# Cross-attention and feed-forward: unrolled pairs of batches instead of blocks of four, GELU read from PSUM

## The chip, the cores and the metric

The kernel runs on one core of a Trainium2 chip. The metric is the device time of one execution in microseconds; of several runs the median stands. All times inside the kernel come from one profiled execution.

## What is computed

16 batches of 128 tokens with 512 features go through one transformer block with cross-attention. The reference, cut to its core:

```python
def xattn(q, k, v, Wq, Wk, Wv, Wfc, bfc):       # 32 heads of 16, 8 groups of keys/values
    qh = (q @ Wq.T).reshape(N, S, 32, 16).transpose(0, 2, 1, 3)
    kh, vh = ...                                 # (k @ Wk.T), (v @ Wv.T): 8 groups, repeated 4 times
    attn = softmax(einsum('bhqd,bhkd->bhqk', qh, kh) / 4)
    out = einsum('bhqk,bhkd->bhqd', attn, vh).transpose(0, 2, 1, 3).reshape(N, S, 512)
    return out @ Wfc.T + bfc
def ffn(x, w_gating, w_linear):                  # hidden 2048, operands fp8 e4m3, results bf16
    return qdot(gelu(qdot(x, w_gating[0])) * qdot(x, w_gating[1]), w_linear)
x = x + xattn(layernorm(x), ctx, ctx, Wq, Wk, Wv, Wfc, bfc)
x = x + ffn(layernorm(x), w_gating, w_linear)
```

## The kernel before

The order of every engine's work is written out by hand, with semaphores between the engines. Work goes in four blocks of four batches (`NB = 4`, 512 tokens). The middle blocks are two rounds of one hardware loop (`Fori`), the first and the last block are written out. One block `t` has three stretches on TensorE (PE):

- **Projections**: values (`project_v`), queries (`project_q`, four groups) and the turned x of the new block, between which the last batch of block `t - 1` gets its output projection. Each fp32 operand is split in a high and a low part, so a product is three matmuls (`three`). ScalarE (ACT) copies the high part out of PSUM, VectorE (DVE) subtracts it to give the low part. The SP queue then moves keys and queries into stacked tiles `ks`, `qs` (`stack_k`, `stack_q`, twelve DMAs each).
- **Feed-forward of block t - 1**: 16 steps `u`. `up_gate` and `up_ff` are four fp8 matmuls of 512 columns each, into the banks G[0] and G[1]; ACT's `up_out` copies gate and ff to bf16 and applies GELU to the bf16 gate; DVE multiplies (`product`) and clamps to fp8 (`act_fp8`). Beside them run score matmuls of block `t`, of which DVE takes the maxima.
- **Slots**: one slot `n` for each of the 32 tiles (batch, group). `scores_t` gives the transposed scores, with the negated maxima as extra rows (`negated`, `turn_max`, `max_rows`, `stack_max`); ACT takes the exponential twice, as fp32 `p32` and fp16 `phi` (`weights`); GpSimd (POOL) subtracts to give `plo` (`weights_lo`); three slots later (`LAG`) PE weighs the values (`weigh_values`), and DVE sums and divides (`sums`, `divide`). In the same slots run the down projection of block `t - 1` (`down`), the remaining scores, output projection, residual and second norm of each batch, and the turned x and keys of block `t + 1`.

The weights come in 29 chunks of 512 KB (0 keys and values, 1 and 2 queries, 3 and 4 output projection, 5 to 20 gate and ff, 21 to 28 down). Those from 5 on are clamped and converted to fp8 by DVE (`weight_fp8`), most of them in the queries and slots of block 0. After the last block comes a tail with only feed-forward work: `last_up_step`, `last_down`, `down_out` (ACT copies the result to bf16 `y`), `finish` (DVE adds it) and `store`.

Of the kernel before, what the change touches and what calls it, by code (L numbers as in the profile page):

```python
# [20 lines left out]
NB = 4  # L21
TOK = NB * SEQ
BLOCKS = BATCHES // NB
# [7 lines left out]
NEG, QUARTER = -1.0, HD ** -0.5  # L31
# [3 lines left out]
PBUF = LAG + 1  # L35
VPARTS = 3
VW = VPARTS * HD + 1
UHEADS = 2 * HPG
USES = HEADS // UHEADS
CHUNK = 1024  # L40
MAX_ROWS = 4
SROWS = 96


W_KV, W_Q, W_FC, W_GATE, W_LIN = 0, 1, 3, 5, 5 + HT
CHUNKS = W_LIN + HT // 2


LIN_PIECES_FIRST = [(0, 5), (5, 10), (10, 11), (11, 12), (12, 15), (15, 16), (16, 16), (16, 16)]
LIN_PIECES = [(0, 0), (0, 1), (1, 4), (4, 6), (6, 9), (9, 12), (12, 16), (16, 16)]  # L50


W_PLACES = 6
W_PLACES_LATE = (0, 1, 4)
W_SLOTS = 15
W_LAG = 5

W_BEFORE_MOVES = [(W_PLACES, 9), (9, 11), (11, W_SLOTS)]
W_AT_QUERY = [(5, 6), (6, 8), (8, 9), (9, 11)]
SLOTS = TILES + LAG + 1  # L60
K_MOVES = PAIRS * 3
Q_MOVES = 3

SCORE_ORDER = {
    True: [b_s for pair in range(PAIRS - 1) for b_s in ((0, 2 * pair), (0, 2 * pair + 1), (1, 2 * pair))]
    + [(0, GROUPS - 2), (0, GROUPS - 1), (1, GROUPS - 2)] + [(1, s) for s in range(1, GROUPS, 2)]
    + [(b, s) for b in range(2, NB) for s in range(GROUPS)],
    False: [(b, s) for b in range(NB) for s in range(GROUPS)],  # L70
}
BESIDE = {
    True: {0: 2, 1: 1, 2: 2, 3: 1, 4: 2, 5: 1, 6: 2, 7: 1, 8: 2, 9: 2, 10: 2},
    False: {4: 2, 5: 2, 6: 2, 7: 2, 10: 2, 11: 2, 12: 2, 13: 2, 14: 1, 15: 3},
}
IN_SLOT = {
    True: {0: 1, 2: 1, 3: 1, 6: 1, 7: 2, 8: 1, 9: 1, 10: 2, 12: 1, 13: 1, 15: 1, 16: 1},
    False: {1: 1, 2: 1, 3: 1, 5: 1, 6: 1, 7: 1, 9: 1, 10: 1, 11: 1, 12: 1, 13: 1, 15: 1},
}


MAX_BESIDE = {True: 8, False: 9}
NEGATED_IN_SLOT = {True: {7: 2, 16: 3}, False: {6: 2, 15: 3}}
MAX_IN_SLOT = {True: {3: 1, 12: 2, 17: 3}, False: {1: 1, 9: 2, 17: 3}}


def score_table(first):

    order, n, beside, in_slot, before = SCORE_ORDER[first], 0, {}, {}, {}
    for u in range(HT):  # L90
        if u == MAX_BESIDE[first]:
            before[0] = n
        k = BESIDE[first].get(u, 0)
        beside[u] = order[n:n + k]
        n += k
    for slot in range(TILES):
        if slot in MAX_IN_SLOT[first]:
            before[MAX_IN_SLOT[first][slot]] = n
        k = IN_SLOT[first].get(slot, 0)
        in_slot[slot] = order[n:n + k]  # L100
        n += k
    assert n == TILES
    return beside, in_slot, before


SCORES = {first: score_table(first) for first in (True, False)}

LAST_STEPS = ([(u, 0, 2) for u in range(3)] + [(u, 0, 3) for u in range(3, 7)]
              + [(u, 2, NB) for u in range(3)] + [(u, 3, NB) for u in range(3, 7)]
              + [(u, 0, NB) for u in range(7, HT)])  # L110

LAST_TURN_OUT, LAST_X2, LAST_PROJECT_OUT, LAST_RESIDUAL, LAST_NORM2, LAST_X2_2 = 1, 2, 2, 2, 3, 5
LAST_LIN = [(0, HT - 3), (HT - 3, HT)]

TURN_OUT, OUT_PARTS = 13, 14
PROJECT_OUT = {16: (0, 1), 17: (1, 2), 19: (2, 3), 20: (3, 4)}
RESIDUAL, NORM2, TURN_X2 = 20, 23, 24

DOWN_OUT, FINISH = 6, 8

CONTEXT_IN_SLOT = {True: {11: 0, 18: 1, 19: 2, 23: 3}, False: {16: 0, 18: 1, 19: 2, 23: 3}}
STATS_IN_SLOT = {True: {18: 0, 25: 1, 26: 2, 27: 3}, False: {23: 0, 25: 1, 26: 2, 29: 3}}
K_SLOT = TILES


def xattn_ffn_kernel(nc, x_d, ctx_d, w_d, bfc_d, out_d):

    ctx = ExitStack()
    with ctx:
# [21 lines left out]
        ident = sb("ident", [P, P], F32)  # L156
        max_sel = sb("max_sel", [P, 2, P], F32)
        half_neg = sb("half_neg", [P, NB], F32)

        stage, act8 = shared([("stage", [P, 2, CHUNK], F32)], [("act8", [P, HT, TOK], FP8)])
        stage2 = sb("stage2", [P, CHUNK], F32)
        xin = sb("xin", [P, NB, D], F32)
        x1 = sb("x1", [P, NB, D], F32)
        xn2 = sb("xn2", [P, D], F32)

        cin, khl = shared([("cin", [P, KT, TOK], F32)], [("khl", [P, 2, 2, TOK], F32R)])

        cq = sb("cq", [P, 2, KT, TOK], F32R)  # L170
        xT, p32, phi, plo = shared(
            [("xT", [P, 2, KT, TOK], F32R)],
            [("p32", [P, PBUF, TOK], F32), ("phi", [P, PBUF, TOK], F16), ("plo", [P, PBUF, TOK], F16)])
        parity = sb("parity", [P, 2], F32)
        spare = sb("spare", [P, 1], F32)
        xn, qs = shared([("xn", [P, NB, D], F32)], [("qs", [P, PAIRS, HPG, TOK], F32R)])
        ks = sb("ks", [P, PAIRS, 2, TOK], F32R)
        vt = sb("vt", [P, NB, GROUPS, VW], BF16)
        vhalf, vsum, vrest, gate, ff, prod = shared(
            [("vhalf", [P, NB, P], F32), ("vsum", [P, NB, P], F32), ("vrest", [P, NB, P], F32)],  # L180
            [("gate", [P, 2, TOK], BF16), ("ff", [P, 2, TOK], BF16), ("prod", [P, 2, TOK], BF16)])
        mx = sb("mx", [P, 2, 2, PAIRS, HPG], F32)
        mneg = sb("mneg", [P, P], F32R)
        mrow = sb("mrow", [64, 2, P], F32R)
        osum = sb("osum", [P, 2, P], F32)
        orec = sb("orec", [P, 2, UHEADS], F32)
        ao = sb("ao", [P, D], F32)
        stage3, aoT = shared([("stage3", [P, CHUNK], F32)], [("aoT", [P, 2, KT, P], F32R)])
        x2T = sb("x2T", [P, KT, TOK], FP8)
        y = sb("y", [P, D], BF16)  # L190
# [4 lines left out]
        bn2 = sb("bn2", [P, 6], F32)  # L195
        mv2 = sb("mv2", [P, 2], F32)
        var2 = sb("var2", [P, 1], F32)
        rstd2 = sb("rstd2", [P, 1], F32)
# [4 lines left out]
        x_bank = [T[0], G[0], A[1], T[1]]  # L203
        k_bank = A[0]
        x2_bank = [A[1], A[1], T[0], G[1]]
        last_x2_bank = [None, None, T[0], T[1]]
        last_up = [(A[0], A[1]), (G[0], O[0])]


        x_in = [sem(f"x_in{b}") for b in range(NB)]  # L210
        x1_in = [sem(f"x1_in{b}") for b in range(NB)]
        c_in = sem("c_in")
        w_in = [sem(f"w_in{i}") for i in range(W_PLACES)]
        b_in = sem("b_in")
# [1100 lines left out]
```

## Time and profile before

| | us |
|---|---|
| median of three runs | 534.07 (532.03 to 534.3) |
| span of the profiled execution | 530.9 |
| PE, DVE, ACT, POOL busy in it | 456.3, 388.4, 324.8, 207.8 |

The span runs from the first to the last instruction; the runs' times also hold what lies around it, and no time of its own is recorded for the profiled execution. Busy time of PE contains the pipeline latency of its matmuls, so start-to-start times say more about a stream than durations do.

### The profile page before, as it was taken

What the parts mean: (1) busy time and instruction counts of PE and PEld (TensorE: products, weight loads), DVE (VectorE), ACT (ScalarE), POOL (GpSimd) and SP (SyncE); (2) the same over time, 40 slices, a digit from 0 to 9 for tenths busy, and PEclk for the clock granted to TensorE, in tenths of its full rate; (3) what the DMA queues carried; (4) which work ended last, traced back from release to release, by engine and by line L of the source; (5) the groups of instructions that cost most, each with busy time, mean ns of one, the idle gap of its engine ahead of it and who ended that gap; (6) DMA issues with size and microseconds to landing.
All of it is one profiled execution on the core that took longest, in us unless ns stands there. A gap on an engine that the chain in (4) does not pass through costs nothing.

```text
span 530.9 us, 9268 instructions
## 1 busy us (share of the span) xinstructions
PE 456.3 (86%) x3000; PEld 302.1 (57%) x3000; DVE 388.4 (73%) x765; ACT 324.8 (61%) x639; POOL 207.8 (39%) x196
## 2 busy tenths in 40 slices
PE   3945597679997998898997998898998979989997
PEld 2834475457854565557853555567744646656643
DVE  5945889899635878999536879999546887777541
ACT  4550265564355896883465796883475786875971
POOL 2200376675200057983300067982300076981000
PEclk9985556778999998999999998999998997999999
DMA  8899834440537301113346401114264001110002
GB/s 305 278 230 222 317 140 148 136 158 6 115 80 159 140 25 44 44 41 79 79 99 138 161 2 42 42 40 99 61 136 104 4 4 43 46 51 29 1 2 80
DMA packets 18500, 52.11 MB, mean 98 GB/s; under 512 B 3872, under 2 KB 4896, under 8 KB 16416
## 3 DMA queue, kind: packets, MB, share of 16 engines
q1 hardware_dynamic: 18464, 51.66, 34.3%
q8 instruction: 19, 0.31, 0.2%
q14 instruction: 17, 0.14, 0.1%
HBM read 28.05 MB, written 4.19 MB: 61 GB/s over the span
## 4 chain that ended last, share of the span: by engine, by line
issue 33%; PE 23%; POOL 17%; DVE 16%; DMA 4%; SPq 4%; ACT 2%; POOLq 0%; DVEq 0%; ACTq 0%
POOL plo L1224 12%; SPq L309 3%; PE bank L611 3%; PE bank L456 2%; PE bank L385 2%; DVE ao L1020 2%; DMA qs<-cq 2%; POOL x L1231 2%; PE bank L387 2%; PE bank L386 2%; PE bank L554 2%; PE bank L571 2%; PE bank L577 2%; PE bank L544 2%; POOL rstd L1200 2%
## 5 line engine op out<-in xcount | busy, mean ns | idle before, releaser
L1224 POOL TENSOR_TENSOR plo<-p,phi 128x512 f16<-128x512 f32 x128 | 154.1, 1226 | 194.7 <-ACT phi L762 194.5
L989 DVE TENSOR_REDUCE mx<-bank 128x4 f32<-128x512 f32 x128 | 86.5, 683 | 43.0 <-PE bank L456 41.0
L759 ACT ACTIVATE p<-bank 128x512 f32<-128x512 f32 x128 | 78.3, 612 | 29.0 <-PE bank L474 28.3
L456 PE MATMUL bank<-ks,qs 96*128 96x256 f32 x256 | 77.0, 394 | 21.9 <-DMA qs<-cq 19.6
L456 PEld LDWEIGHTS bank<-ks,qs 96*128 96x128 f32 x256 | 54.3, 232 | 42.4 <-issue 13.0
L762 ACT ACTIVATE phi<-bank 128x512 f16<-128x512 f32 x128 | 78.2, 611 | 0.0
L474 PE MATMUL bank<-qs,ks 100*128 100x512 f32 x128 | 67.3, 526 | 2.8 <-ACT phi L762 1.3
L794 ACT CAST ff<-bank 128x512 bf16<-128x512 f32 (+3 forms) x71 | 38.8, 546 | 32.3 <-PE bank L554 30.6
L600 PE MATMUL bank<-wlin,act 128*128 128x512 fp8e4 x192 | 56.9, 400 | 0.0
L489 PE MATMUL bank<-vt,plo 128*128 128x49 bf16 x512 | 48.3, 195 | 2.9 <-POOL plo L1224 2.2
L554 PE MATMUL bank<-x2T,wgate 128*128 128x512 fp8e4 x192 | 50.5, 386 | 0.0
L544 PE MATMUL bank<-x2T,wgate 128*128 128x512 fp8e4 x192 | 50.0, 383 | 0.0
L489 PEld LDWEIGHTS bank<-vt,plo 128*128 128x128 f16 x512 | 36.7, 102 | 22.6 <-issue 7.6
L1200 POOL TENSOR_TENSOR rstd<-var,half_neg 128x1 f32<-128x1 f32 x32 | 21.4, 668 | 71.7 <-DVE var L1040 56.9
L490 PE MATMUL bank<-vt,phi 128*128 128x49 bf16 x512 | 46.1, 190 | 0.0
L1052 DVE TENSOR_TENSOR prod<-gate,ff 128x512 bf16<-128x512 bf16 (+3 forms) x71 | 27.9, 393 | 21.4 <-ACT gate L796 21.4
L792 ACT CAST gate<-bank 128x512 bf16<-128x512 f32 (+3 forms) x71 | 38.4, 541 | 7.1 <-PE bank L571 5.1
L796 ACT ACTIVATE gate<-gate 128x512 bf16<-128x512 bf16 (+3 forms) x71 | 42.1, 593 | 0.0
L1020 DVE TENSOR_TENSOR ao<-osum,orec 128x128 f32<-128x128 f32 x64 | 39.7, 620 | 1.6
L490 PEld LDWEIGHTS bank<-vt,phi 128*128 128x128 f16 x512 | 35.8, 102 | 4.3
L1009 DVE TENSOR_REDUCE osum<-bank 128x128 f32<-128x384 f32 x64 | 35.0, 547 | 3.0 <-PE bank L490 2.9
L1060 DVE TENSOR_SCALAR act<-prod 128x512 fp8e4<-128x512 bf16 (+3 forms) x71 | 28.4, 401 | 8.0 <-DVE prod L1052 0.7
(104 smaller groups left out, 837.7 us busy)
## 6 DMA issues: line engine op xcount, KB each, us to landing
stage<-in_w SPq DMA_DIRECT2D x24, 512.0 KB, 3.9
qs<-cq SPq DMA_DIRECT2D x48, 256.0 KB, 5.0
ks<-khl SPq DMA_DIRECT2D x48, 128.0 KB, 2.4
xin<-in_x SPq DMA_DIRECT2D x16, 256.0 KB, 5.5
cin<-in_ctx SPq DMA_DIRECT2D x4, 1024.0 KB, 5.0
x<-in_x SPq DMA_DIRECT2D x16, 256.0 KB, 2.8
out<-x SPq DMA_DIRECT2D x16, 256.0 KB, 2.0
x<-in_w SPq DMA_DIRECT2D x5, 512.0 KB, 6.9
```

The source lines that it names most:

```text
L456: mm = pe.matmul(A[(n + 1) % 2][:, 2 * SEQ * j:2 * SEQ * (j + 1)], qs[0:SROWS, pair, j0 + j, tok(i)], ks[0:SROWS, pair, :, tok(i)], start= ...
L474: pe.matmul(T[n % 2][:, :], ks[0:SROWS + MAX_ROWS, g // 2, g % 2, tok(i)], qs[0:SROWS + MAX_ROWS, g // 2, :, tok(i)], start=True, stop=Tru ...
L489: pe.matmul(out, plo[:, n % PBUF, tok(j)], vt[:, i, g, :], start=True, stop=False)
L490: mm = pe.matmul(out, phi[:, n % PBUF, tok(j)], vt[:, i, g, :], start=False, stop=True)
L544: mm = pe.matmul(G[0][:, :], wgate8[:, u, k, 0, :], x2T[:, k, :], start=k == 0, stop=k == KT - 1)
L554: mm = pe.matmul(G[1][:, :], wgate8[:, u, k, 1, :], x2T[:, k, :], start=k == 0, stop=k == KT - 1)
L600: mm = pe.matmul(G[0][:, :], act8[:, h, tok(i)], wlin8[:, h, :], start=h == 0, stop=h == HT - 1)
L759: act.activation(p32[:, n % PBUF, :], T[n % 2][:, :], ACT.Exp, scale=QUARTER).then_inc(p32_ok, 1)
L762: act.activation(phi[:, n % PBUF, :], T[n % 2][:, :], ACT.Exp, scale=QUARTER).then_inc(phi_ok, 1)
L989: dve.tensor_reduce(mx[:, i % 2, :, pair, j0:j0 + 2].rearrange("p a j -> p j a"), A[(n + 1) % 2][:, :].rearrange("p (j a k) -> p j a k", j ...
L1020: dve.tensor_tensor(ao[:, u * P:(u + 1) * P].rearrange("p (h d) -> p h d", h=UHEADS), osum[:, b, :].rearrange("p (h d) -> p h d", h=UHEADS ...
L1224: pool.tensor_tensor(plo[:, n % PBUF, :], p32[:, n % PBUF, :], phi[:, n % PBUF, :], ALU.subtract).then_inc(plo_ok, 1)
```

## The change

Work goes in eight pairs of two batches (`NB = 2`, 256 tokens), all written out, without a loop. `qs`, `ks` and `vt` are double buffered; x has a ring of three pairs. A pair `p` has two stretches:

- **Slots** (16 tiles, 20 slots): attention of pair `p`, the down projection of pair `p - 1`, and all projections of pair `q = p + 1` (`prepare`): keys in slot 1, values in 2 and 3, turned x in 4 and 5, queries in 6 to 9 (in pair 0: 5, 6 and 7, 8 and 9, 10 to 13).
- **Units** (8): the up projection of pair `p`, one batch and four hidden tiles in a unit, as 16 matmuls of 128 columns for each of gate and ff, beside the 16 score steps of pair `q`.

ACT applies GELU to the gate's PSUM bank directly and copies ff, so one of three ACT operations of a step goes. The result of the down projection is added from PSUM, without the copy `y`. DVE's maxima are written negated, in one part instead of two, so `negated` goes and `stack_max` has two DMAs instead of four. The reciprocal of the sums is kept in PSUM. The second norm is written as fp8 and turned by an fp8 matmul. Fifteen of the 24 feed-forward chunks are clamped by POOL and cast by ACT, nine by DVE. Exponential and GELU tables are loaded by small activations at fixed places.

```diff
-NB = 4
+NB = 2
+RING = 3
+UH = 4
+W_EARLY, W_CAST_SLOTS = 4, 4
+W_CLAMPED = [c for c in range(W_GATE, CHUNKS) if c < W_GATE + 8 or c > W_LIN]
+W_DVE = [c for c in range(W_GATE, CHUNKS) if c not in W_CLAMPED]
+W_PLACE = (["st0", "st1", "q0", "q1", "q2", "q3", "x", "p", "st0", "st1", "q0", "q1", "q2"]
+           + ["q3", "x", "st0", "st1", "q0", "q1", "q2", "q3"]
+           + ["x", "st0", "st1", "st0", "st1", "st0", "st1", "st0"])
+S_K = {True: 5, False: 1}
+S_V = {True: (6, 7), False: (2, 3)}
+S_X = {True: (8, 9), False: (4, 5)}
+S_Q = {True: (10, 11, 12, 13), False: (6, 7, 8, 9)}
+TURN_OUT, PROJECT_OUT, RESIDUAL, TURN_X2 = 11, (12, 13), 14, 17
+CHUNK_SLOT = dict(enumerate(W_DVE))
 # SP
+            stack_q(0)
+            for c in range(W_FIRST_LOADS + 1, 14):
+                load_chunk(c)
+            stack_max(0, 0)
+            for c in range(14, 16):
+                load_chunk(c)
+            stack_max(0, 1)
+            for c in range(16, 21):
+                load_chunk(c)
...
+                    stack_k(q)
+                    if p:
+                        store(p - 1, 0)
+                    else:
+                        load_chunk(W_LIN)
+                    stack_q(q)
+                    if p == 0:
+                        for c in range(W_LIN + 1, CHUNKS):
+                            load_chunk(c)
 # PE
+            def up(p, k, part):
+                i, v = divmod(k, UPB)
...
+                for h in range(UH):
+                    for kk in range(KT):
+                        mm = pe.matmul(out[:, h * SEQ:(h + 1) * SEQ], wgate8[:, UH * v + h, kk, part, :], x2T[:, i, kk, :],
+                                       start=kk == 0, stop=kk == KT - 1)
+                for k in range(UNITS):
+                    up(p, k, 0)
+                    if q < NP:
+                        if k == UNITS // 2:
+                            turn_max(q, 0)
+                        scores(q, *divmod(2 * k, GROUPS))
+                    if k == 1:
+                        project_out(p, 1, 0, 2)
+                    if k == 3:
+                        turn_x2(p, 1)
+                    up(p, k, 1)
+                    if k == 0:
+                        turn_out(p, 1)
+                    if q < NP:
+                        scores(q, *divmod(2 * k + 1, GROUPS))
+                    if k == 1:
+                        project_out(p, 1, 2, KT)
 # ACT
-                act.copy(gate[:, b, cols], gate_bank[:, cols]).then_inc(gate_ok, 1)
-                act.wait_ge(ff_done, HT * f + step + 1)
-                act.copy(ff[:, b, cols], ff_bank[:, cols]).then_inc(ff_ok, 1)
-                act.wait_ge(gate_ok, HT * f + step + 1)
-                act.activation(gate[:, b, cols], gate[:, b, cols], ACT.Gelu_apprx_tanh).then_inc(gelu_ok, 1)
+            def gate_out(p, k):
+                u = UNITS * p + k
+                act.wait_ge(gate_done, u + 1)
+                if u >= 2:
+                    act.wait_ge(prod_ok, u - 1)
+                act.activation(gate[:, u % 2, :], up_bank[k % 2][0][:, :], ACT.Gelu_apprx_tanh).then_inc(gelu_ok, 1)
+            for h in range(2):
+                context_hi(1, h)
+            select_rows()
+            for c in W_CLAMPED[0:W_EARLY]:
+                chunk_cast(c)
+            max_rows(0, 0)
+                    if first and n < W_CAST_SLOTS:
+                        chunk_cast(W_CLAMPED[W_EARLY + n])
+                    if n == TILES - 1:
+                        gelu_table()
+                for k in range(UNITS):
+                    gate_out(p, k)
+                    if k == 3:
+                        x2_out(p, 1)
+                    ff_out(p, k)
+                    if k == 0:
+                        out_hi(p, 1)
+                    if first and k < W_LATE:
+                        chunk_cast(W_CLAMPED[k - W_LATE])
+                    if q < NP:
+                        if k == UNITS // 2:
+                            max_rows(q, 0)
...
+                if q < NP:
+                    exp_table()
 # DVE, in the slots
+                    if first and n in CHUNK_SLOT:
+                        chunk(CHUNK_SLOT[n])
```

## Rows read from the trace of the kernel before

**Rows 1.** One line's instructions in two blocks: duration ns min/median/max, first and last start:

```profile
L408 PE MATMUL bank<-wv,cq x32: 277/386/415, 249.1 to 254.4; 128*128 128x256 f32 x32
L408 PE MATMUL bank<-wv,cq x32: 277/281/385, 367.4 to 371.1; 128*128 128x256 f32 x32
```

**Rows 2.** Stretches: length, busy PE, PEld, DVE, ACT, POOL, clock, DMA share, GB/s:

```profile
71.00:128.00 57.00, 44.38 (x321) 32.46 (x319) 53.95 (x99) 32.25 (x64) 41.05 (x37) 0.69 0.35 122
...
245.00:260.00 15.00, 13.16 (x92) 11.98 (x89) 11.74 (x24) 6.96 (x13) 2.98 (x3) 0.89 0.58 140
260.00:272.00 12.00, 12.00 (x55) 8.63 (x54) 4.24 (x8) 3.19 (x7) 1.68 (x2) 1.00 0.00 0
272.00:310.00 38.00, 34.99 (x175) 18.43 (x173) 26.19 (x56) 27.96 (x51) 0.00 (x0) 1.00 0.55 139
310.00:363.00 53.00, 47.15 (x417) 31.57 (x416) 48.90 (x92) 39.96 (x81) 46.18 (x41) 0.97 0.10 32
...
513.00:531.00 18.00, 14.01 (x65) 6.13 (x63) 4.13 (x8) 3.55 (x7) 0.00 (x0) 0.97 0.16 60
```

**Rows 3.** Who waited for whom, us in all, times, longest:

```profile
ACT ff L794 <- PE bank L554: 30.6, 48, 4.2
```

**Rows 4.** Timeline of the start: start, us, what, idle before:

```profile
33.01 4.96 ACT L813 CAST ks<-max_sel 32x256 fp32r<-32x256 f32 x16
54.52 0.26 ACT L752 CAST mrow<-bank 64x128 fp32r<-64x128 f32 x1 [16.55 <-PE bank L463]
...
58.66 0.71 PE L474 MATMUL bank<-qs,ks 100*128 100x512 f32 x1
```

**Rows 5.** Timeline of PE, streams at the high clock:

```profile
255.38 0.40 PE L387 MATMUL bank<-xT,wq 128*128 128x512 f32 x1
...
257.48 0.40 PE L387 MATMUL bank<-xT,wq 128*128 128x512 f32 x1
...
513.04 13.98 PE L611 MATMUL bank<-wlin,act 128*128 128x512 fp8e4 x64
...
495.10 0.39 PE L571 MATMUL bank<-x2T,wgate 128*128 128x128 fp8e4 x4
495.33 0.39 PE L577 MATMUL bank<-x2T,wgate 128*128 128x128 fp8e4 x4
...
478.14 0.20 PE L489 MATMUL bank<-vt,plo 128*128 128x49 bf16 x1
...
478.56 0.60 PE L571 MATMUL bank<-x2T,wgate 128*128 128x256 fp8e4 x4
```

**Rows 6.** Groups by line: busy us, mean ns, idle before; below, two of a timeline:

```profile
L1224 POOL TENSOR_TENSOR plo<-p,phi 128x512 f16<-128x512 f32 x128 | 154.1, 1226 | 194.7 <-ACT phi L762 194.5
L989 DVE TENSOR_REDUCE mx<-bank 128x4 f32<-128x512 f32 x128 | 86.5, 683 | 43.0 <-PE bank L456 41.0
L796 ACT ACTIVATE gate<-gate 128x512 bf16<-128x512 bf16 x57 | 36.0, 632 | 0.0
L792 ACT CAST gate<-bank 128x512 bf16<-128x512 f32 x57 | 33.1, 581 | 1.9 <-PE bank L544 1.5 <-PE bank L571 0.3
L1231 POOL TENSOR_TENSOR x<-x,bias 128x512 f32<-128x512 f32 x16 | 22.2, 1387 | 0.7 <-DMA x<-in_x 0.7
L800 ACT ACT_TABLE_LOAD x4 | 5.1, 1283 | 0.1
...
357.03 0.65 ACT L759 ACTIVATE p<-bank 128x512 f32<-128x512 f32 x1
357.52 0.64 ACT L762 ACTIVATE phi<-bank 128x512 f16<-128x512 f32 x1
```

**Rows 7.** SP's moves (ns of issue), and chunk loads (us to landing):

```profile
L301 SPq DMA_DIRECT2D ks<-khl x48: 541/591/994, 22.2 to 373.7; - x48
L309 SPq DMA_DIRECT2D qs<-cq x48: 507/1252/1714, 33.7 to 400.7; - x48
stage<-in_w SPq DMA_DIRECT2D x24, 512.0 KB, 3.9
```

More of the change, by code:

```diff
@@ L76 @@
[L76 to L103, printed above, removed]
@@ L413, in turn_x, with project_v @@
[L413 to L422 removed]
+            def project_v(q, b):
+                if b == 0:
+                    take_bank("V", q)
+                out = a_bank("V", q)[:, 2 * P * b:2 * P * b + 2 * P]
+                for k in range(KT):
+                    for part in (1, 0):
+                        mm = pe.matmul(out, cq[:, part, k, tok(b)], wv[:, k, :, :].rearrange("p a n -> p (a n)"),
+                                       start=k == 0 and part == 1, stop=k == KT - 1 and part == 0)
+                if b == NB - 1:
+                    mm.then_inc(v_done, 1)
@@ new lines, in prepare @@
+            def prepare(q, n):
+                first = q == 1
+                if n == S_K[first]:
+                    project_k(q)
+                for b in range(NB):
+                    if n == S_V[first][b]:
+                        project_v(q, b)
+                for i in range(NB):
+                    if n == S_X[first][i]:
+                        turn_x(q, i)
+                for j in range(HPG):
+                    if n == S_Q[first][j]:
+                        project_q(q, j)
+            for i in range(NB):
+                turn_x(0, i)
@@ L646, in step @@
+            project_k(0)
+            for b in range(NB):
+                project_v(0, b)
+            for j in range(HPG):
+                project_q(0, j)
+            for s in range(GROUPS):
+                scores(0, 0, s)
+            turn_max(0, 0)
+            for p in range(NP):
+                first, q = p == 0, p + 1
+                n_scores = 0
                 for n in range(SLOTS):
-                    i, g = divmod(n, GROUPS)
                     if n < TILES:
-                        scores_t(t, n)
@@ L650, in step @@
-                    if not first and n < TILES:
-                        down(t - 1, i, *(LIN_PIECES if i else LIN_PIECES_FIRST)[g])
-                    if n in MAX_IN_SLOT[first]:
-                        turn_max(t, MAX_IN_SLOT[first][n])
-                    for b, s in in_slot.get(n, []):
-                        scores(t, b, s)
-                    if n == K_SLOT and not last:
-                        project_k(t + 1)
-                    if n == TILES + 1:
-                        project_out(t, NB - 2)
@@ L660, in step @@
-                    if n == TILES + 2 and not last:
-                        turn_x(t + 1, 0)
-                    if 0 <= n - LAG < TILES:
-                        weigh_values(t, n - LAG)
-                    for b in range(NB - 1):
-                        if n == GROUPS * b + TURN_OUT:
-                            turn_out(t, b)
-                    for b in range(NB - 2):
-                        if n - GROUPS * b in PROJECT_OUT:
-                            project_out(t, b, *PROJECT_OUT[n - GROUPS * b])
-                        if n == GROUPS * b + TURN_X2:
-                            turn_x2(t, b)
@@ L672, in step @@
[L672 to L693 removed]
+                        scores_t(p, n)
@@ new lines, in _ @@
+                    for s in range(n_scores, n_scores + S_SCORES[first].get(n, 0)):
+                        scores(p, 1, s)
+                    n_scores += S_SCORES[first].get(n, 0)
+                    if p and n < TILES:
+                        r_i, g = divmod(n, GROUPS)
+                        lo, hi = 2 * g, 2 * g + 2
+                        down(p - 1, r_i, lo, hi)
+                    if n >= LAG and n - LAG < TILES:
+                        weigh_values(p, n - LAG)
+                    if n == S_MAX[first]:
+                        turn_max(p, 1)
```

1498 lines of the change are left out of this document (656 added, 842 removed).

## The prediction, made before the changed kernel was run

> **What bounds the kernel now.** I read the stretches of one middle block first. Block starts lie 118.3 us apart [rows 1], so two batches cost 59.1 us. In all of its stretches PE is busy for 88 to 100% of the time, and the granted clock is at or near 1.0, the 2.4 GHz level; no other engine exceeds 92% [rows 2]. DVE is the closest rival (48.9 of 53 us) and only in the slots (the softmax stretch, 310 to 363 us). In the feed-forward stretch (272 to 310) ACT has 28 of 38 us of work and DVE 26, while PE has 35. The waits say the same: ACT waits 30.6 us for PE before it copies `ff`, in 48 places [rows 3]. So a shorter GELU path is not time by itself; the block is a PE budget plus the places where PE stands.
>
> The start is different. The row of maxima of the first batch is copied at 54.5 us, and the first `scores_t` runs at 58.7 [rows 4]. From 71 to 128 us PE has 44 us of work in 57 and the mean clock is 0.69, so over half of it at the 1.2 GHz level, while DVE, which converts the chunks, is busy for 54 [rows 2]. Last, the end: feed-forward work of the last block, with PE busy for 14.0 of the last 18 us.
>
> **PE's budget for a pair after the change.** Prices are start-to-start times of rows at the high clock [rows 5]: a 512-column fp32r matmul 0.233 us (2.10 us over nine steps); a 256-column one 0.12 (31 steps in 3.7 us [rows 1]); an fp8 matmul of 512 columns 0.216 (64 in 13.98 with the tail); of 128 columns 0.057 (four in 0.23); sixteen value matmuls, each with its weight load, 0.42, so the eight of a tile 0.21; two score matmuls of 256 columns 0.26 with a hand-over. A `scores_t` takes one 512-column slot, 0.235, a 128-column fp32 transpose 0.1.
>
> Slots of a pair: 16 `scores_t` 3.8, 32 down matmuls 6.9, 16 `weigh_values` 3.4, K, V and Q of the next pair 12+16+48 matmuls of 256 columns 9.1, `turn_x` and one `turn_out` 1.2, one `project_out` 2.8, the fp8 `turn_x2` 0.2: 27.4 us. Units: 256 `up` matmuls of 128 columns 14.4 (before 64 of 512 columns for the same columns, 13.8), 16 scores 4.2, the other `project_out` 2.8, turns 0.7: 22.1. Sum 49.5, against 100 per four batches by the same prices in the kernel before: halving the width of matmuls is nearly neutral. In a block before, the 100 become about 107 us busy by the stretches, which is 0.1 us for each hand-over between groups; 16 slots and eight units (0.15) make 2.8 here, so 52.3 us of busy PE.
>
> At this point a rule of the Trainium skill speaks against the change. The rows show 0.057 us per 128-column fp8 matmul, each with its own weight load, and the value pairs show a 128x128 weight load and a matmul every 0.026 us, so the load is hidden [rows 5]. The page "TensorE: Matmul & The Clock Gate", section "Back-to-back issue gap", gives about 81 ns for a sustained stream of loads and 128-column matmuls. By rows the 256 cost 14.4 us a pair, by the page's figure 20.7. The rows here are bursts of eight at most, the change issues 16 in a row, so this is a rival below.
>
> **Where PE will stand in a pair.** I followed the code order of every engine with these prices: ACT 0.49 us start to start for a 512-wide PSUM read, POOL 1.16 to 1.23 per `plo`, DVE 0.6 to 0.7 per maximum or low part, 1.28 for a table load [rows 6]. T0 is the end of the last `up` matmul of the pair before.
> - ACT copies `ff` (to 0.7), loads the exp table (to 2.2) and ends `phi` 0 at 3.2; PE fills this with the last scores, two down pairs and K. No stall. GELU table loads double in number, eight instead of four [rows 6], and those of the exponential as well.
> - Q needs the low part of both turned x: `turn_x` 1 ends at 9.9, ACT copies it behind `weights(5)` at 11.0, DVE subtracts by 11.7, PE is there at 10.8: 0.9.
> - `turn_out` sits in slot 11, one slot after the last value matmul that it needs, and sum, reciprocal and quotient take 1.2 of DVE: 0.4. `project_out` one slot later waits for high and low part of `aoT` (0.5 and 0.65 plus latency): 0.6.
> - Drain: PE ends slot 15 at 29.7. `phi` 15 is done at 30.4. POOL has `plo` 14, the `rstd` of the second norm and `plo` 15 one after the other until 32.5, DVE applies the norm, PE turns it, ACT copies it at 33.7. The up projection of batch 0 can't start before that. PE has 0.9 us of work in those 4.0: 3.1. Before, a block paid its drain once in four batches.
> - Units: `turn_x2` of batch 1 waits for residual, `rstd` and norm behind a maximum and a product on DVE: 0.75; `turn_max` waits for the eighth maximum: 0.6; the score two places later waits for the bank that `max_rows` frees, and ACT copies it only after `ff` of the same unit: 1.0.
>
> Sum 7.3, so 59.6 by this count; I take 59 us per pair, since some waits overlap the hand-overs already counted. Bounds: 56 if half of the stalls vanish, 62 if DVE in the units (two maxima, product and clamp, 2.1 us of the 2.4) falls behind.
>
> **What is removed and costs nothing.** The bf16 copy of the gate goes: 64 times 0.58 us, 37 us of ACT [rows 6]; the cover is PE, which in a unit needs 2.3 to 2.4 us against ACT's 1.1. A GELU that reads PSUM isn't in the trace; between the bf16 one (632 ns) and the exp from PSUM (0.65 us) the choice doesn't matter. The copy to `y`, the two `negated` and half of the `mrow` moves go too, all off PE's path; `finish` reads PSUM directly. All of this makes ACT and DVE idle more. Only at the end it counts: the copy to `y`, 0.6 us.
>
> **The start and pair 0.** x, keys, values and queries are half as many, so the queries end near 24 us instead of 33.7; the twelve `qs` moves carry half (0.6 us of issue each by the `ks` row, which has that size, not 1.25 [rows 7]): scores from 28.5 to 35.5. Then ACT has, in program order, the context of pair 1 (which waits for all `qs` moves, 34.5), `select_rows` 5 us [rows 4], four casts of 0.95 (as 1024 elements are twice the 0.49 of 512) and only then `max_rows`: 44.9. First `scores_t` near 48, 10.7 us earlier than before.
>
> Slots of pair 0: ACT casts one chunk in each of slots 0 to 3, so these take 2 us each. DVE converts chunk 16 in slot 3, but SP loads it behind `stack_max(0, 1)`, which waits for `max_rows` in slot 5 (58.7); with 3.9 us to land [rows 7] it comes at 64. DVE stands from 56.3 to 64 and with it `sums`, so PE stops at slot 7. Chunk 21 in slot 8 is loaded behind the twelve `ks` moves of pair 1 (70.1 to 76.7), lands at 80.4, and stands ahead of both `xT` low parts, hence of Q at 83.4. Q, two `turn`s and `project_out` follow, first at the low clock, to 96.4, the drain to 101. That is 53 us of slots. Units: 26 us as above, but ACT casts chunks 22 to 28 in units 0 to 6, and the first of them is loaded behind the `qs` moves (105), clamped by POOL and cast at 110 to 111; two staging places then make a ring of load, clamp, cast of about 3.5 us a chunk. The last cast ends near 129. POOL's clamp of 1024 fp32 is not in the trace: between 1.2 (`plo`, half the elements) and 2.8 (two of its 1.39 us additions [rows 6]); I take 1.5. So T0 of pair 0 is 129 us, bounds 119 (both chunk waits hidden, as an early slot's DVE work may be late anyway) and 134.
>
> **The end.** Pair 7 has no next pair: slots are bound by POOL (start at 3.3, 16 times 1.16, `rstd`) to 22.7, units 19.6 (`up` 14.4, `project_out` 2.8, turns 0.7, waits 1.7), down 6.9, finish and store 3.4 (before 3.9, from 527.0 [rows 5] to 530.9, with the copy to `y`): 53 us, bounds 51 and 56.
>
> **Sum.** 129 + 6 x 59 + 53 = 536 us of span. The profiled span before is 530.9 and the median of the runs 534.07; I carry the 3.2 us between them: 539 us, 1% slower.
>
> **Rivals.**
> 1. Faster: the pipeline closes PE's gaps. For it: no block boundary at which PE does only projections with POOL idle; DVE, at 92% in the slots before, falls to about 21 of 32 us. Against it: the drain, which no other engine's speed removes. At 56 us a pair: 129+336+53 = 518, time 521. It decides as soon as a pair takes under 57.7 us with my pair 0, or pair 0 ends by 121. If both are at their better end: 509.
> 2. No difference: 58 us a pair and 129: 530, time 533. The GELU part alone ends here.
> 3. The page's rule: 6.3 us more per pair, 50 in all, 589. The rows speak against it; 4%.
> 4. Clock: the drain and the stalls of pair 0 drop PE to the low level at each pair. Of 52 us a pair some 5 would double: 570. The slots before kept 0.97 with 11% idle; 4%.
>
> **Chances.** My forecast (slower, 534 to 552) 37%, rivals 3 and 4 together 8%, faster 36%, no difference 19%. What this kernel's measurement can tell from no change is about 0.5% (2.7 us). So faster 0.36, same 0.19, slower 0.45. The range leaves out about 1 in 10 at each side: 515 (pair 56, pair 0 a little better) to 554 (61 a pair, pair 0 at 132); the forecast's own is 534 to 552.
>
> **What would show it.** Starts of `scores_t` 0 of successive pairs 59 us apart; a PE gap of about 3 us ahead of the first `up` group of each pair; DVE idle 6 to 8 us ahead of the conversions of chunks 16 and 21; ACT idle ahead of the first late cast; ACT's wait for PE in the units larger, not smaller. `up` groups of 16 taking 0.90 us say that the page's figure doesn't hold here, 1.3 us that it does. I am wrong if gaps inside the pair sum to less than 4 us or if the stalls of pair 0 aren't there.

## The result and the profile after

The changed kernel takes 562.58 us (median, 561.55 to 564.49); the kernel before took 534.18 us (532.03 to 538.9) beside it. The ratio is 1.050, with a 95% interval of 1.044 to 1.056. Slower was the likeliest of the three outcomes in the forecast, but 539 us was far too low and the range ended at 554. The profiled span is 560.9 us against 530.9.

**Where the 30 us lie.** The first `scores_t` of a block or pair marks the same place in both programs. Below, one such line for a middle block before and one each for two successive pairs after: a line's instructions in a stretch, durations in ns (min/median/max), first and last start.

```profile
L474 PE MATMUL bank<-qs,ks x32: 392/474/776, 188.8 to 237.9; 100*128 100x512 f32 x32
```

```profile
L436 PE MATMUL bank<-qs,ks x16: 390/401/481, 259.2 to 289.0; 98*128 98x512 f32 x16
L436 PE MATMUL bank<-qs,ks x16: 391/402/482, 320.4 to 350.3; 98*128 98x512 f32 x16
```

A middle pair takes 61.2 us (320.4 - 259.2). Set side by side for four batches at a time, with the starts read in the same way:

| us | before | after | difference |
|---|---|---|---|
| up to the first `scores_t` | 58.7 | 51.6 | -7.1 |
| block 0; pairs 0 and 1 | 130.1 | 146.6 | +16.5 |
| block 1; pairs 2 and 3 | 118.1 | 122.2 | +4.1 |
| block 2; pairs 4 and 5 | 117.7 | 122.4 | +4.7 |
| last block and tail; pairs 6 and 7 and the end | 106.3 | 118.1 | +11.8 |

The steady state costs 4 to 5 us per four batches; the two ends cost 28, of which the earlier start gives back 7. The steady stretches of the table side by side, block 1 before and pairs 2 and 3 after (columns as in [rows 2]):

```profile
188.80:306.90 118.10, 107.43 (x738) 70.77 (x737) 90.75 (x181) 78.14 (x150) 50.91 (x46) 0.97 0.30 77
```

```profile
198.20:320.40 122.20, 109.32 (x1182) 89.63 (x1181) 81.33 (x173) 71.72 (x139) 48.68 (x46) 0.97 0.25 66
```

PE is busy for 1.9 us more and stands 2.2 us more (12.9 against 10.7). The mean granted clock is 0.97 in both: in the trace before it falls to the 1.2 GHz level for 3.4 us twice in this block too (from 202.1 and from 249.9 us). So the clock, though it will turn out to be missing from the forecast, isn't what sets the middle of the two kernels apart.

**One middle pair.** Two stretches of pair 3, its slots and its units, beside [rows 2] (length, then busy PE, PEld, DVE, ACT, POOL, clock, DMA share, GB/s), and the 3.4 us in which its first `up` groups run:

```profile
259.00:294.00 35.00, 29.83 (x285) 22.20 (x283) 21.77 (x50) 25.02 (x50) 22.63 (x22) 1.00 0.32 76
294.00:320.50 26.50, 25.23 (x310) 22.99 (x310) 19.20 (x39) 11.13 (x21) 1.70 (x2) 0.94 0.16 52
...
294.20:297.60 3.40, 3.40 (x32) 3.31 (x31) 1.90 (x5) 0.60 (x1) 0.96 (x1) 0.51 0.48 160
```

ACT has 11 us of work in the 26.5 of the units and DVE 19: neither is the bound. But the clock is 0.94 there, and for 3.4 us it is 0.51: TensorE runs at the 1.2 GHz level just where the units begin. What PE waited for in the slots and in the units (us, times, longest):

```profile
PE bank L491 <- DVE xn L906: 1.2, 1, 1.2
PE bank L454 <- DVE ao L882: 1.0, 1, 1.0
PE bank L349 <- DVE xT L792: 0.8, 1, 0.8
PE bank L468 <- DVE ao L882: 0.7, 1, 0.7
PE bank L349 <- DVE aoT L792: 0.5, 1, 0.5
PE bank L420 <- DVE mneg L859: 0.5, 1, 0.5
...
PE bank L413 <- ACT mrow L664: 0.8, 1, 0.8
PE bank L513 <- ACT x2T L687: 0.5, 1, 0.5
PE bank L491 <- DVE xn L906: 0.2, 1, 0.2
```

Together 6.2 us. The largest of these waits lies in the drain, the stretch between the last slots' work and the first `up` matmul. Its timeline shows which chain PE waits for (start, us, idle before):

```profile
288.17 0.39 PE L436 MATMUL bank<-qs,ks 98*128 98x512 f32 x1
288.43 0.69 DVE L896 TENSOR_TENSOR xr<-xr,bank 128x512 f32<-128x512 f32 x1 [3.07 <-PE bank L351]
289.16 0.69 DVE L898 BATCH_NORM_STATS2 bn<-xr 128x6 f32<-128x512 f32 x1
...
289.75 1.16 POOL L1037 TENSOR_TENSOR plo<-p,phi 128x512 f16<-128x512 f32 x1 [1.19 <-ACT phi L674]
290.87 0.54 POOL L1021 TENSOR_TENSOR rstd<-var,half_neg 128x1 f32<-128x1 f32 x1
...
291.44 1.36 DVE L906 TENSOR_SCALAR xn<-xr,mv,rstd 128x512 fp8e4<-128x512 f32 x1 [0.15 <-POOL rstd L1021]
...
292.95 0.38 PE L491 MATMUL bank<-ident,xn 128*128 128x128 fp8e4 x4 [1.23 <-DVE xn L906]
293.37 0.60 ACT L687 ACTIVATE x2T<-bank 128x512 fp8e4<-128x512 f32 x1 [1.20 <-PE bank L491]
...
294.02 1.84 PE L513 MATMUL bank<-x2T,wgate 128*128 128x128 fp8e4 x16 [0.48 <-ACT x2T L687]
...
296.20 1.70 PE L513 MATMUL bank<-x2T,wgate 128*128 128x128 fp8e4 x16
```

The output projection ends at 288.4. Residual, statistics and variance end at 290.25; `rstd` waits until POOL is through with the `plo` that runs; the norm takes 1.36 us; turn and copy follow: 5.6 us until the first `up` matmul. PE has some 2.5 us of work in them, 1.8 without a gap and then three bursts of about 0.2. Then the `up` groups of 16 begin at the low clock, and their rows show 1.84 and 1.70 us where such a row shows 1.05 at the high clock (below, with the fillers).

**Pair 0.** DVE's waits between 51 and 107 us:

```profile
DVE wlin L806 <- DMA xr<-in_w: 7.9, 1, 7.9
DVE wgate L806 <- DMA stage<-in_w: 7.3, 1, 7.3
```

These are the waits for chunks 21 and 16, as forecast. The slots of pair 0 take 55.4 us and its units 27.9.

### The profile page after: what moved, and what is told of

It reads as the page before. It is cut to its first block, busy times and chain, and to the rows that moved or that the text cites. A ratio compares the mean times of both kernels' runs of the same rounds, so it can differ in the third digit from the quotient of the medians.

```text
span 560.9 us, 11949 instructions
## 1 busy us (share of the span) xinstructions
PE 454.8 (81%) x4720; PEld 371.1 (66%) x4720; DVE 340.0 (61%) x704; ACT 312.1 (56%) x590; POOL 214.6 (38%) x210
## 4 chain that ended last, share of the span: by engine, by line
PE 43%; DVE 22%; ACT 9%; issue 8%; POOL 8%; DMA 5%; SPq 5%; POOLq 0%; ACTq 0%; DVEq 0%
PE bank L513 11%; PE bank L349 6%; DVE mneg L859 6%; POOL plo L1037 5%; PE bank L350 5%; PE bank L351 5%; PE bank L528 4%; PE bank L413 4%; PE bank L436 2%; DVE xn L906 2%; DVE prod L913 2%; DMA bias<-in_bfc 2%; DVE cq L792 2%; DVE act L921 2%; PE bank L468 2%
## 5 line engine op out<-in xcount | busy, mean ns | idle before, releaser
L513 PE MATMUL bank<-x2T,wgate 128*128 128x128 fp8e4 x2048 | 144.4, 228 | 3.9 <-ACT x2T L687 3.9
L513 PEld LDWEIGHTS bank<-x2T,wgate 128*128 128x128 fp8e4 x2048 | 123.9, 102 | 13.2 <-issue 5.0
L859 DVE TENSOR_REDUCE mneg<-bank 128x4 fp32r<-128x512 f32 x128 | 86.2, 687 | 34.8 <-PE bank L413 34.8
L528 PE MATMUL bank<-wlin,act 128*128 128x512 fp8e4 x256 | 75.0, 384 | 2.6 <-ACT wlin L616 2.6
L695 ACT ACTIVATE gate<-bank 128x512 bf16<-128x512 f32 x64 | 38.2, 597 | 52.5 <-PE bank L513 52.5
L700 ACT CAST ff<-bank 128x512 bf16<-128x512 f32 x64 | 37.5, 586 | 48.3 <-PE bank L513 48.2
L436 PE MATMUL bank<-qs,ks 98*128 98x512 f32 x128 | 57.8, 452 | 6.1 <-DMA qs<-mrow 4.3
L454 PEld LDWEIGHTS bank<-vt,plo 128*128 128x128 f16 x512 | 36.4, 97 | 31.5 <-DVE ao L882 16.5
L349 PE MATMUL bank<-xT,wq 128*128 128x256 f32 x128 | 39.1, 306 | 14.9 <-DVE xT L792 14.9
L792 DVE TENSOR_TENSOR cq<-bank,cq 128x512 fp32r<-128x512 f32 x16 | 11.0, 691 | 49.3 <-ACT cq L657 49.3
L1021 POOL TENSOR_TENSOR rstd<-var,half_neg 128x1 f32<-128x1 f32 x16 | 8.9, 558 | 77.1 <-DVE var L902 77.1
L872 DVE TENSOR_REDUCE osum<-bank 128x128 f32<-128x384 f32 x64 | 35.7, 558 | 2.2
L350 PE MATMUL bank<-xT,wq 128*128 128x256 f32 x128 | 36.7, 286 | 0.0
L351 PE MATMUL bank<-xT,wq 128*128 128x256 f32 x128 | 36.5, 285 | 0.0
```

Of the source, the lines that this page charges most:

```text
L349: pe.matmul(out, a[1], b[0], start=first, stop=False)
L350: pe.matmul(out, a[0], b[1], start=False, stop=False)
L436: pe.matmul(T[n % 2][:, :], ks[rows, p % 2, g // 2, g % 2, tok(i)], qs[rows, p % 2, g // 2, :, tok(i)], start=True, stop=True).then_inc(st ...
L454: pe.matmul(out, plo[:, (TILES * p + n) % PBUF, j * SEQ:(j + 1) * SEQ], vt[:, p % 2, i, g, :], start=True, stop=False)
L513: mm = pe.matmul(out[:, h * SEQ:(h + 1) * SEQ], wgate8[:, UH * v + h, kk, part, :], x2T[:, i, kk, :], start=kk == 0, stop=kk == KT - 1)
L528: mm = pe.matmul(G[i][:, :], act8[:, i, h, :], wlin8[:, h, :], start=h == 0, stop=h == HT - 1)
```

## The experiments

Each kernel differs from one of the two by the edit shown; of longer edits only the lines that matter are shown. Its time stands beside 562.6 us for the changed kernel; all ratios are to the kernel before, run on the same chip. "Slots" are counted from a pair's first `scores_t` to its first `up` matmul, "units" from there to the start of its last one.

**GELU alone, in the kernel before, and GELU undone, in the changed kernel.** The first:

```diff
-                act.copy(gate[:, b, cols], gate_bank[:, cols]).then_inc(gate_ok, 1)
+                act.activation(gate[:, b, cols], gate_bank[:, cols], ACT.Gelu_apprx_tanh).then_inc(gelu_ok, 1)
                 act.wait_ge(ff_done, HT * f + step + 1)
                 act.copy(ff[:, b, cols], ff_bank[:, cols]).then_inc(ff_ok, 1)
-                act.wait_ge(gate_ok, HT * f + step + 1)
-                act.activation(gate[:, b, cols], gate[:, b, cols], ACT.Gelu_apprx_tanh).then_inc(gelu_ok, 1)
```

> The kernel before with one part of the change alone: GELU reads the gate in PSUM and the bf16 copy is gone, 64 copies of 0.58 us (37 us of ScalarE). My theory: ScalarE is covered by TensorE in the feed-forward stretch, so 534 us stays within 1 us of 534 (532 to 535), and ScalarE's wait for TensorE ahead of the copy of ff grows from 30.6 us by about as much as the copies took. Rival (the shorter chain gate to product to down projection was on the path of TensorE): 64 times 0.1 to 0.3 us less, 515 to 528 us.

The second puts the copy and the GELU on it back, behind the copy of ff, in the same form.

> The changed kernel (562.6 us) with the bf16 copy of the gate and the GELU on that copy put back. My theory: 64 more copies of ScalarE's in units where it waits 2.3 us less than TensorE needs: within 2 us of 562.6; at most +1 to +3 us from pair 0, where ScalarE also casts chunks in the units. Rival (with 512-wide units for one batch ScalarE has become the bound of the units): +0.5 us a unit, 64 units, 590 us or more.

Alone: 531.72 us, ratio 0.994 (0.990 to 0.997): a small gain, 3 us, where I expected at most 1. Its profiled span is only 1.2 us shorter; after the last block's first `scores_t` it is 2.0 shorter (104.3 against 106.3 us), up to there 0.8 longer. Undone: 572.37 us, ratio 1.074 (1.067 to 1.081), 10 us more than the changed kernel. For the changed kernel neither theory holds: ACT isn't the bound of the units (that would have given 590 us), nor is the copy free. What PE waited for over the whole span, the copy back in:

```profile
PE bank L491 <- DVE xn L908: 14.1, 16, 2.2
...
PE bank L413 <- ACT mrow L664: 10.3, 7, 2.3
...
PE bank L349 <- DVE aoT L794: 8.5, 14, 1.2
...
PE bank L436 <- ACT phi L674: 4.7, 7, 1.5
```

and in the changed kernel:

```profile
PE bank L491 <- DVE xn L906: 12.2, 16, 1.2
...
PE bank L413 <- ACT mrow L664: 6.7, 7, 1.8
...
PE bank L349 <- DVE aoT L792: 4.2, 8, 0.6
...
PE bank L436 <- ACT phi L674: 1.6, 2, 0.9
```

The four waits grow by 12.9 us. On the other side the undone kernel has four falls of the clock at the start of a pair's units where the changed kernel has six (see the fillers), about 3 us less, and the difference of the spans is 9.2. Three of the four waits are for a short step (the row of maxima, the high part of the turned output, the first exponentials of the next pair) that ACT issues in order behind the unit's copies; the fourth, for the norm, is DVE's, and why it grows wasn't looked into. ACT idles for most of a unit, but not in those 0.6 us. That the order does it is shown below for the row of maxima alone; for the other two it is read from the waits.

**Fillers in the drain.**

```diff
+FILL = 3
...
+                    if p and q < NP and n >= TILES and n < TILES + 3:
+                        take_bank("S", q, 0, 0)
+                        for rep in range(FILL):
+                            pe.matmul(a_bank("S", q, 0, 0)[:, :], wgate8[:, 0, 0, 0, :], wlin8[:, 0, :], start=True, stop=True)
```

> The changed kernel with three unused fp8 matmuls of 512 columns added on TensorE in each of the slots 16, 17 and 18 of pairs 1 to 6 (54 in all, their result is read by nobody), at the place where it stands ahead of the up projection. It adds work and takes no wait away. My theory: the granted clock falls to the 1.2 GHz level for about 3.4 us at the start of each pair's units because TensorE has little to do in the drain; kept busy, it stays at the 2.4 GHz level, and the first 16-matmul groups take 0.88 us instead of 1.7 to 1.84: about 1.7 us a pair, 6 pairs, 10 us less, 552 to 555 us. Rival (the drain costs only its standing time, and the fillers at 0.22 us each fit in it): 562.6 within 1 us; rival 2 (the fillers delay the drain's own transposes): 563 to 568.

557.63 us (ratio 1.044, 1.038 to 1.050): 5 us less, with 54 useless matmuls more. That is half of the size expected: the units went from 26.0 to 24.4 us, but the slots grew by 0.65 us (34.8 to 35.5). The timeline of the same place:

```profile
294.08 1.05 PE L514 MATMUL bank<-x2T,wgate 128*128 128x128 fp8e4 x16
294.94 0.48 PE L414 MATMUL bank<-ks,qs 96*128 96x256 f32 x2
295.27 1.07 PE L514 MATMUL bank<-x2T,wgate 128*128 128x128 fp8e4 x16
```

Its clock after the drain is the high one, and the units are 1.6 us shorter for it. In the changed kernel such a fall stands in pairs 2 to 7 (units of 26.0, in pair 7 of 21.1 instead of 19.6 us), in all some 9.5 us; pair 1 has none. Against it stand longer slots in pairs 2 to 6, four times 0.65 and 1.1 in pair 6, 3.7 in all; up to the start of pair 2 nothing is won (198.4 against 198.2 us). That leaves 5.6, and the span is 5.5 shorter. So work in the drain takes the falls away, but something else can do it too: pair 7 of this kernel has no fillers and keeps its clock, and so do pairs 3, 4 and 7 of the kernel with GELU undone, with slots of 35.2, 35.7 and 26.1 us. Also, 16 matmuls of 128 columns, each with its weight load, take 0.86 us from start to start (294.08 to 294.94), 0.054 us each.

**Chunks loaded earlier.**

```diff
             stack_max(0, 0)
-            for c in range(14, 16):
+            for c in range(14, 22):
                 load_chunk(c)
             stack_max(0, 1)
-            for c in range(16, 21):
-                load_chunk(c)
```

and without the later load of chunk 21.

> The changed kernel with only the order of SP's loads changed: chunks 16 to 21 are loaded ahead of the move of the second batch's maxima in pair 0 instead of behind it, chunk 21 ahead of the twelve ks moves of pair 1 instead of behind them. My theory: VectorE's idle stretches of 7.3 us ahead of the conversion of chunk 16 and 7.9 us ahead of that of chunk 21 go, and the slots of pair 0 shrink from 55.4 us to 41 to 47: 548 to 554 us. Rival (VectorE catches up later in the slots anyway, or TensorE at the low clock is the bound of pair 0): 560 to 563 us.

549.8 us (ratio 1.028, 1.023 to 1.034), 12.8 less, most of the 16.5 us of pairs 0 and 1 in the table. The two waits of DVE are gone, the slots of pair 0 take 42.3 us instead of 55.4, its units 29.2 instead of 27.9. What lengthens the units isn't shown: with the old order of loads they took 27.8 to 29.1 us in the kernels here that leave the GELU part alone.

**Down matmuls moved into the drain.**

```diff
+LATE_DOWN = {16: (8, 11), 17: (11, 14), 18: (14, 16)}
...
-                        lo, hi = 2 * g, 2 * g + 2
+                        lo, hi = (2 * g, 2 * g + 2) if r_i == 0 else (g, g + 1)
                         down(p - 1, r_i, lo, hi)
+                    if p and n in LATE_DOWN:
+                        down(p - 1, 1, *LATE_DOWN[n])
```

> The changed kernel with the down projection of the pair before spread differently: of the second batch one matmul instead of two goes into each of slots 8 to 15, and the other eight go into slots 16, 17 and 18 (3, 3, 2) ahead of the value matmuls, where TensorE stands; the second finish moves from slot 17 to 18. No work is added or removed. My theory (the drain is standing time set by the chain of the second norm and by POOL, and it also costs the clock): the eight matmuls, 1.7 us, fill idle time, and as with the unused fillers the up groups start at the high level, 1.6 us: 2.5 to 3.3 us for each of seven drains, 17 to 23 us, 540 to 546 us. Rival (the drain starts when TensorE ends slot 15, so it starts earlier and ends earlier by less than it gains, or POOL's plo is the bound of the late slots): only the clock's 5 us, 557 us.

552.97 us (ratio 1.038, 1.033 to 1.042), 9.6 less; I expected 17 to 23. The units run at the full clock (24.4 us; in pair 3 the fall has moved into the slots, 35.8 us), but the first `up` matmul comes only 0.65 us earlier (34.2 after the first `scores_t` instead of 34.8), though eight matmuls, 1.7 us, left the slots. PE ran ahead into `turn_out`, whose wait rose from 0.7 to 1.1 us, and the rest was lost to the chain of the norm, which starts with the output projection and not with the end of slot 15. Each theory had one half.

**The row of maxima ahead of the copy of ff.** `max_rows(q, 0)` moves up two lines in ACT's fifth unit.

> The changed kernel with only the order of ScalarE in the fifth unit changed: the move of the row of maxima out of its bank stands ahead of the copy of ff instead of behind it. My theory (the copies of ScalarE cost time only where a small move that TensorE waits for is queued behind them; the GELU part put back cost 10 us in this way): TensorE's wait of 0.8 us ahead of the third score group goes, 7 times, 4 to 6 us, 557 to 559 us. Rival (the wait passes to the next unit, because ff comes 0.3 us later): 561.5 to 563 us.

557.68 us (ratio 1.045, 1.040 to 1.050), 4.9 less. The 0.8 us wait for `mrow` has vanished from every pair, so the short step's place in ACT's queue was its cause.

**The norm earlier.**

```diff
-TURN_OUT, PROJECT_OUT, RESIDUAL, TURN_X2 = 11, (12, 13), 14, 17
+TURN_OUT, PROJECT_OUT, RESIDUAL, TURN_X2 = 11, (12, 12), 13, 16
```

> The changed kernel with only the slots of the out projection of the pair's first batch and of what follows it changed: both halves in slot 12 (before: 12 and 13), residual in slot 13 (14), the turn of x2 in slot 16 (17). No work is added or removed. My theory now (the drain is the chain from the last out projection to the first up matmul: residual, statistics, variance 1.85 us, POOL's rstd behind the plo that runs, 1.15, norm 1.4, turn, copy and hand-overs 1.2, 5.6 us in all): the chain starts 1.2 us earlier and the up projection too, until the last plo holds it, 1.0 to 1.4 us in each of 8 pairs, 551 to 555 us. Rival (the pace of POOL's 16 plo, 1.16 us each with the rstd among them, sets the last value matmul whatever the norm does): 561 to 564 us.

551.0 us (ratio 1.029, 1.024 to 1.034), 11.6 less, the best of the one-line edits. The slots of a pair shrink from 34.8 to 33.9 us; and the units take 24.4 us in pairs 2, 4 and 5 too, as in pair 1 before, while pairs 3, 6 and 7 keep their long ones. Pairs 2 and 3, the start of their units (columns as above):

```profile
231.00:235.00 4.00, 3.66 (x65) 3.46 (x62) 2.73 (x7) 2.14 (x4) 2.93 (x3) 1.00 0.42 135
290.00:294.00 4.00, 3.79 (x43) 3.70 (x44) 2.44 (x6) 0.90 (x2) 2.60 (x3) 0.63 0.44 140
```

The same drain, 33.9 us after the first `scores_t` in both, once keeps the 2.4 GHz level and once loses it. So an earlier norm spares the clock in some pairs only: of the 11 us some 6 are the slots and 5 are three pairs' clock.

**All of it together.** First the down matmuls, the earlier `max_rows`, the earlier loads, and chunks 22 and 23 ahead of pair 1's `qs` moves:

> The changed kernel with the later down matmuls, the earlier move of the row of maxima, the earlier loads of chunks 16 to 21, and chunks 22 and 23 loaded ahead of the twelve qs moves of pair 1 instead of behind them. If the effects are separate stalls on TensorE they add up: 562.6 - 12.8 (early loads) - 20 (down) - 5 (row of maxima) - 1 to 3 (chunks 22 and 23): 521 to 526 us, faster than the kernel before (535). Rival (they share one slack, what one gives back the next one had already): 530 to 538 us.

529.83 us, ratio 0.993 (0.990 to 0.996): 0.7% faster than the kernel before, where I expected about 2%. With the measured sizes instead of the expected ones the sum is 562.6 - 12.8 - 9.6 - 4.9 = 535, less 1 to 3 for the two chunks. So the effects add up, and a little more; what I had wrong was the size of the down part. A pair takes 57.9 us here.

> The kernel with all four of these changes, and the down projection of the very last pair's first batch moved into its last three units, into a free bank. My theory: in those units TensorE stands for 1 to 3 us of 21, and the store of that batch no longer lies at the end: 1 to 3 us below the kernel without it. Rival: the units of the last pair are bound by TensorE, no difference within 0.5 us.

530.38 us, ratio 0.994 (0.991 to 0.997): no difference to the kernel without it, as the rival said.

> The combined kernel (529.8 us) with the same change of slots. In it TensorE ends slot 15 0.9 us earlier than in the changed kernel, but the first up matmul comes only 0.65 us earlier. My theory (the norm's chain holds it): with the chain started earlier the down matmuls moved into the drain pay off, 1.2 to 2 us a pair, 514 to 521 us. Rival (POOL holds it): 528 to 531 us.

527.55 us, ratio 0.987 (0.982 to 0.991), 2.3 less; I expected 9 to 16. A middle pair gains nothing (57.8 us instead of 57.9); what is gained lies in pairs 0 and 1 (128.7 instead of 132.6 us together), and pair 5 loses 1.5 of it by a fall of the clock. The timeline of pair 3 tells why the middle pairs stay:

```profile
268.13 0.81 PE L528 MATMUL bank<-wlin,act 128*128 128x512 fp8e4 x3
...
270.58 0.38 PE L491 MATMUL bank<-ident,xn 128*128 128x128 fp8e4 x4 [1.44 <-DVE xn L908]
270.80 0.81 PE L528 MATMUL bank<-wlin,act 128*128 128x512 fp8e4 x3
...
271.65 0.59 PE L528 MATMUL bank<-wlin,act 128*128 128x512 fp8e4 x2
...
272.29 1.05 PE L513 MATMUL bank<-x2T,wgate 128*128 128x128 fp8e4 x16
```

PE stands 1.4 us at the turn of x2, now in slot 16, and five of the eight matmuls that should fill that time are queued behind it. The next two kernels place the down matmuls by the waits that were seen:

```diff
+DOWN_AT = {False: (0, 2, 4, 6, 8, 9, 10, 14, 16), True: (0, 0, 0, 2, 4, 6, 8, 12, 16)}
+LATE_DOWN = {10: (0, 1), 11: (1, 4), 12: (4, 7), 13: (7, 8), 14: (8, 9), 15: (9, 10), 16: (10, 12), 17: (12, 14),
+             18: (14, 16)}
```

> The combined kernel with the norm started earlier and with the 32 down matmuls of a pair placed where TensorE was seen to wait: of the first batch four in slot 6 and four in slot 7 (none in slots 0 and 1 of pair 1, where they wait 4 us for the last cast chunk), of the second three each in slots 11 and 12 (waits for ao and aoT, 1.1 and 0.7 us), one each in 10, 13, 14 and 15, two each in 16, 17 and 18; turn_max of the second batch in slot 1 instead of 0. If each wait is filled by work from elsewhere: another 1 to 2 us in each of six pairs and 2 to 3 us in pair 1: 503 to 513 us. Rival (the slots with less down work are bound by the exp and plo chain, so nothing is gained by moving): within 2 us of the combined kernel with the norm started earlier.

524.92 us, ratio 0.982 (0.977 to 0.986); 2.6 less, where I had put 12 or more: a middle pair goes from 57.8 to 57.1 us. I take it that the slots which lost the matmuls are then bound by the exponentials and `plo`; no run separates this. And with six in slot 16 and none behind the turn, `16: (10, 16)`, the second finish back in slot 17:

> The kernel of the run before with six down matmuls in slot 16, ahead of the turn of x2, and none in slots 17 and 18 (there: two each in 16, 17 and 18), the second finish in slot 17 instead of 18. In the kernel with the norm started earlier TensorE waits 1.4 to 1.6 us for the norm at the turn of x2 in slot 16, and the work put into slots 17 and 18 stands behind that wait. My theory: ahead of it the four matmuls, 0.9 us, are hidden, and the first up matmul comes 0.4 to 0.9 us earlier in each of seven drains: 519 to 522 us. Rival (POOL's last plo, which ends 0.9 us before the first up matmul, already sets it): 524 to 525 us.

521.15 us, ratio 0.975 (0.971 to 0.979), 3.8 less, at the good end of what was expected. The wait at the turn is 0.8 us, the clock of the span 0.954 (0.923 in the changed kernel), every middle pair takes 56.7 us. This version of the pairs is 2.5% faster than the kernel before.

## Why the prediction was wrong

**Right**: the direction, and that PE stays the bound of the middle pairs; the drain, its place and its size (from the end of slot 15 to the first `up` matmul 4.0 us forecast, 3.8 measured, 290.2 to 294.0); both chunk waits of DVE (6 to 8 us forecast, 7.3 and 7.9 measured); the units of pair 0 (28 forecast, 27.9 measured). In the slots ACT's and DVE's load left room, as written. Part of it was luck. The stalls of a pair were 6.2 us and not 7.3, but PE was busy for 55.1 us (29.83 + 25.23) and not 52.3; 1.6 of that is the clock, and the other 1.2 cancels what the stalls had too much. Without the clock a pair takes 59.5 us, next to my count of 59.6, though its first `up` matmul came 35.1 us after the last one of the pair before, not 33.7, and its units took 24.4 us, not the 25.9 that the count leaves.

**The step that failed most is the clock**, which rival 4 named and for which the sum has no term. I gave it 4% because "the slots before kept 0.97 with 11% idle", and as a rival it had the wrong size (some 5 us of each pair). Measured: 3.4 us at 0.51, 1.6 us a time, in six pairs, 9.5 of the 24.9 us that the span was above the forecast; with work in the drain the six falls are gone. I also misread my own rows: 0.97 over 53 us and 0.89 over 15 are 1.6 us each of lost clock, and the trace has a fall of 3.4 us in either (from 321.6 and from 249.9 us). The kernel before paid two falls per four batches, as the new one does; the budget at high-clock prices held them only hidden in the price of a hand-over.

The other terms: the first `scores_t` 51.6 instead of 48, as ACT's copy of the next context, which waits for the last `qs` move to land, began at 38.7 us and not at 34.5; pair 0's last `up` matmul at 134.9 instead of 129, beyond my own bound of 134; five pairs 61.1 instead of 59, of which 1.6 is the clock and 0.6 my rounding down of my own count of 59.6 because "some waits overlap", for which no row stood; pair 1, which waits for the late casts at its start, 63.0; the tail 57.4 instead of 53. There the slots of pair 7 end 25.9 us after pair 6, not 22.7: I had let POOL's 16 `plo` and the `rstd` end them and left out the norm, turn and copy that follow, and the last units lost 1.5 us to the clock. In all: +5.9 up to the end of pair 0, +14.6 in six pairs, +4.4 in the tail, 24.9 of span. No stage was off by more than 9%, but all leaned the same way, and the range let only some of them be late at once.

**The GELU part**: that it "costs nothing", covered by PE, was false in the new structure. It is worth 10 us there and 3 in the old. I costed ACT by its load in a unit (1.1 of 2.4 us) and didn't ask which short steps stand behind the copy in ACT's queue. Rival 2, that the GELU part alone ends at 533, was near (531.7).

**The page's rule**: rows forecast 0.90 us for a group of 16, measured 0.86 at the high clock (above, with the fillers). The Trainium skill ("TensorE: Matmul & The Clock Gate", section "Back-to-back issue gap") gives about 81 ns for each of such a stream, an estimated 1.3 us for a group; the traces here show 54 ns in streams of 16, so the measurement decides against it for this kernel. Rival 3 is out, and so is the width of the matmuls as the cause of the 30 us.

What stays open: what decides whether a drain loses the clock (with the earlier norm, pairs 2 and 3 differ with the same lengths); where the 3 us of the GELU part in the kernel before come from; and of the 4 to 5 us that the middle costs per four batches, only that PE has about 2 us more work and 2 to 3 us more standing is read from the rows, and no run takes them apart. An `rstd` ahead of the running `plo`, and a norm on another engine, weren't tried.

## What to carry to other kernels

Halving a block doubles its drains, and a drain can cost twice: its standing time and, where TensorE falls to the low level in it, what comes behind. Count such falls in the kernel before as well, since only their difference sets two kernels apart, and don't read 0.97 as a clock that was kept. Look at the granted clock just after each stall, not only at the mean, and move real work there, ahead of the instruction that waits and not behind it. An engine with half of its time idle still delays whoever waits for a short step queued behind a long one: ask of each removed operation what stood behind it in the queue. And when the terms of a sum come from a list of waits, don't round the list down.

## What was unexpected of the hardware

One and the same norm, 128x512 fp32 on VectorE, takes 1.36 us at 291.44 beside POOL's `plo` and 0.54 us at 307.36 in the units, where POOL is idle:

```profile
L906 DVE TENSOR_SCALAR xn<-xr,mv,rstd x16: 540/954/1364, 104.3 to 541.7; 128x512 fp8e4<-128x512 f32 x16
```

All eight norms that meet a running `plo` take 1361 to 1364 ns, and the eight in the units 540 to 547. One of these, at 121.25 us, has a POOL clamp starting 0.11 us behind it, and there it is the clamp that is longer, 1.33 us instead of 1.04. So 0.8 us of the drain is the two engines in each other's way. The Trainium skill ("SBUF — State Buffer", section "Who interferes with whom") says that VectorE and GpSimd share one pair of ports under an exclusive lock; these durations agree with it. The quotient fits too. With both operands in SBUF it took up to 1296 ns in the kernel before, and 273 to 293 in the 11 of 64 that met no work of POOL; with the reciprocal in PSUM all 64 take 277 to 289 ns, though 49 of them meet POOL.
